# Two graph layers on eight cores: the first projection split into x W2 ahead and x W1 behind

## Chip, cores, metric

One Trainium2 chip (trn2), 8 cores, one graph of the batch on each core, no traffic between cores. The time is the device time in microseconds of the slowest core. The kernel before took 78.86 us (median of two timed runs, 78.71 and 79.02).

## What is computed

For each of 8 graphs with 1024 nodes and 256 features, in fp32:

```python
deg = sum(adj, -1)                                   # layer 0
agg = (adj @ x) / max(deg, 1e-6)
x1  = layernorm(x + relu(concat([x, agg]) @ W.T))    # W is [256, 512]: W1 for x, W2 for agg
Ah  = adj + I                                        # layer 1
dh  = rsqrt(sum(Ah, -1))
out = layernorm(x1 + relu((dh * Ah * dh.T) @ x1 @ kernel + bias))
```

The kernel uses that concat([x, agg]) W^T = x W1 + (adj (x W2)) / deg, so that x is projected first and the aggregation runs over y = x W2. The degree comes out of the same products, from two columns of ones behind y.

## The kernel before, in words

Each matrix is split into a rounded part ("hi", made by ScalarE) and the rest ("lo", made by VectorE as raw minus hi). A product of two matrices is then three TensorE products: hi hi, hi lo and lo hi. All nodes are in 8 tiles of 128 rows, the features in 2 halves f of 128. PSUM has 8 banks of 512 columns, one for each node tile t.

*Front.* SyncE issues the loads: W half 0 (both W2 and W1, 256 KB), x^T tile 0 (128 KB), W half 1 (256 KB), x^T tile 1 (128 KB), three pairs of x^T tiles (256 KB each), then four adjacency tiles (512 KB each), half of x, four more adjacency tiles, the rest. Every load has a semaphore of its own. TensorE begins with WARM = 14 products of constants (`keep_busy`), then `first_products` (L608) works on tiles 0 and 1 as their pieces come, with FILL = 10 more products of constants in the middle of it. Then tiles 2 to 7 follow, six products of 512 columns each: 256 columns of x W2 and 256 of x W1 side by side in the bank. ScalarE's `read_y` (L229) copies both halves out of the bank: y_hi, and x W1 into the tile x1. VectorE's `lower_y` (L342) makes y_lo.

*Aggregation.* `aggregate(t)` (L638) waits until adjacency tile t is split, then makes 24 products of 258 or 256 columns into bank t. The bank's x W1 has been read by then, as y_lo, which is made behind that copy, is waited for.

*Norm.* For pairs of tiles VectorE makes residual, statistics and inverse roots (`residual0`, `inverse_roots0`), ScalarE the square root and the norm (`root0`, `norm0`), and VectorE the low part of the scaled x1 (`lower_x1s`). The diagonal of the adjacency gets its identity from GpSimd and two small SyncE transfers for each tile.

*Second layer and end.* TensorE gathers in three pieces (512, 256 and 256 nodes), projects with the kernel matrix, and VectorE and ScalarE finish. In the last piece `lower_gath(2, 1)` makes 256 columns of gath_lo at once; tiles 6 and 7 are then finished side by side (`unscaled1`, `residual1`), tile 6's moments on ScalarE, tile 7's on VectorE (`finish_last`, L474). SyncE stores tile 7 (L200), then tile 6.

The order of the work is written out by hand for each engine; each engine runs its own list in order and waits on semaphores.

Of the kernel before, what the change touches and what calls it, by code (L numbers as in the profile page):

```python
# [18 lines left out]
XT_GROUPS = ((0, 1), (1, 2), (2, 4), (4, 6), (6, 8))  # L19
WARM = 14  # L20
# [8 lines left out]
def gnn_two_layers(nc, adjT, x, xT_first, xT_pairs, w, k, bias, out, out_last):  # L29
# [7 lines left out]
    with ctx:  # L37
# [14 lines left out]
        xt_raw = sb("xt_raw", [P, T, FT, P], F32, LINE)  # L52
        xt_hi = sb("xt_hi", [P, T, FT, P], F32R, LINE)
        xt_lo = sb("xt_lo", [P, T, FT, P], F32R, LINE)

        w_raw = sb("w_raw", [P, FT, 2 * F])
        w_hi = sb("w_hi", [P, FT, 2 * F], F32R)
        w_lo = sb("w_lo", [P, FT, 2 * F], F32R)
# [42 lines left out]
        w_loaded = [sem(f"w_loaded{f}") for f in range(FT)]  # L101
        xt_loaded = [sem(f"xt_loaded{g}") for g in range(len(XT_GROUPS))]
# [5 lines left out]
        w2_hi_done, w1_hi_done, w_lo_done = sem("w2_hi_done"), sem("w1_hi_done"), sem("w_lo_done")  # L108
        k_hi_done, k_lo_done = sem("k_hi_done"), sem("k_lo_done")
        xt_hi_dve, xt_hi_act, xt_lo_done = sem("xt_hi_dve"), sem("xt_hi_act"), sem("xt_lo_done")  # L110
        y_done, y_lo_done, xw1_out = sem("y_done"), sem("y_lo_done"), sem("xw1_out")
        adj_hi_done, adj_lo_done = sem("adj_hi_done"), sem("adj_lo_done")
# [7 lines left out]
        diag_placed = [sem(f"diag_placed{t}") for t in range(T)]  # L120
# [35 lines left out]

        @block.sync
        def _(sp):
            def load_xt(g):
                t0, t1 = XT_GROUPS[g]  # L160
                source = xT_first[g] if g < 2 else xT_pairs[g - 2]
                sp.dma_start(xt_raw[:, t0:t1], source).then_inc(xt_loaded[g], 16)  # L162
# [7 lines left out]
            def load_w(f):  # L170
                sp.dma_start(w_raw[:, f], w[f]).then_inc(w_loaded[f], 16)  # L171
# [50 lines left out]
        def _(act):  # L222
# [3 lines left out]
            def round_xt(g):  # L226
                t0, t1 = XT_GROUPS[g]
                act.wait_ge(xt_loaded[g], 16)
                copy(xt_hi[:, t0:t1], xt_raw[:, t0:t1]).then_inc(xt_hi_act, 1)  # L229

            def read_y(t):
# [52 lines left out]
            for f in range(FT):  # L284
                act.wait_ge(w_loaded[f], 16)
                copy(w_hi[:, f, 0:F], w_raw[:, f, 0:F]).then_inc(w2_hi_done, 1)
            for g in range(1, len(XT_GROUPS)):
                round_xt(g)
                if g >= 3:
                    read_y(g - 3)  # L290
            read_y(2)
            read_y(3)
            for t in range(TH, T - 1):
                round_adj(t - TH)
                read_y(t)
            read_y(T - 1)
            for t in range(TH - 1, T):
                round_adj(t)
# [10 lines left out]
            for f in range(FT):  # L309
# [16 lines left out]
                                 scale=rstd1[:, T - 2:T - 1]).then_inc(last_scaled_act, 1)  # L326

        @block.vector
        def _(dve):
# [3 lines left out]
            def lower_xt(g):  # L333
                t0, t1 = XT_GROUPS[g]
                minus(xt_lo[:, t0:t1], xt_raw[:, t0:t1], xt_hi[:, t0:t1]).then_inc(xt_lo_done, 1)

            def round_w1(f):
                dve.wait_ge(w_loaded[f], 16)
                nc.vector.tensor_copy(w_hi[:, f, F:2 * F], w_raw[:, f, F:2 * F]).then_inc(w1_hi_done, 1)

            def lower_w(f):
                dve.wait_ge(w2_hi_done, f + 1)  # L342
                dve.wait_ge(w1_hi_done, f + 1)
                minus(w_lo[:, f], w_raw[:, f], w_hi[:, f]).then_inc(w_lo_done, 1)

            def lower_y(t):

                dve.wait_ge(xw1_out, t + 1)
                minus(y_lo[:, t], banks[:, t, 0:F], y_hi[:, t, 0:F]).then_inc(y_lo_done, 1)

            def lower_adj(t):
                dve.wait_ge(adj_hi_done, t + 1)
# [69 lines left out]


# [79 lines left out]
            round_w1(0)  # L503
            dve.wait_ge(xt_loaded[0], 16)
            nc.vector.tensor_copy(xt_hi[:, 0], xt_raw[:, 0]).then_inc(xt_hi_dve, 1)
            dve.wait_ge(xt_hi_dve, 1)
            lower_xt(0)
            round_w1(1)
            lower_w(0)
            for g in range(1, len(XT_GROUPS)):  # L510
                dve.wait_ge(xt_hi_act, g)
                lower_xt(g)
                if g == 1:
                    lower_w(1)
                if g >= 3:
# [251 lines left out]
```

## Time and profile before

| what | us |
|---|---|
| timed runs, median (lowest, highest) | 78.86 (78.71, 79.02) |
| profiled execution, its own time | 78.45 |
| its span on the slowest core (7) | 76.7 |
| spans of the other cores | 75.5 to 76.2 |
| TensorE products, busy | 67.9 (89%) |
| VectorE, busy | 54.4 (71%) |
| ScalarE, busy | 33.8 (44%) |
| GpSimd, busy | 17.1 (22%) |

The profile shows one execution, on its slowest core. Times in rows are microseconds from the first instruction. The span leaves 78.45 - 76.7 = 1.75 us of the execution outside. A row of the timeline reads: start, duration, engine, line, operation, output <- inputs, partitions x elements, count, and in brackets the idle time of the engine before it with what ended it. PE is TensorE's products, PEld its weight loads, DVE is VectorE, ACT is ScalarE, POOL is GpSimd, SPq is SyncE's queue. L593 is the one line through which all products go, L331 that of all "lo" subtractions, L224 that of ScalarE's copies. Products are pipelined: a row's duration is longer than the distance to the next product, so paces are taken from starts.

### The profile page before, as it was taken

Reading aid. Unit: us, or ns where it says so; the run is one execution under the profiler, and the core shown is the slowest. Engines: PE = TensorE matmul, PEld = TensorE weight load, DVE = VectorE, ACT = ScalarE, POOL = GpSimd, SP = SyncE. Lnnn points to the kernel's source line nnn. Section 1 sums busy time; section 2 is a strip of 40 time slices with the busy share of each in tenths; the row PEclk is TensorE's granted clock in tenths of the full one; section 3 lists DMA queues with packets and bytes.
Section 4 is the critical chain, followed back from the end, with each engine's and each line's share of the span. In section 5 each row is a group of like instructions: output and inputs, shape, how many; then the busy total and the mean of one; then the engine's idle time right before and its main releaser. Section 6 shows DMA issues by size and latency. Waiting matters only on the chain.

```text
span 76.7 us, 1303 instructions; the slowest of 8 cores (75.5 to 76.7 us)
## 1 busy us (share of the span) xinstructions
PE 67.9 (89%) x456; PEld 62.6 (82%) x456; DVE 54.4 (71%) x170; ACT 33.8 (44%) x72; POOL 17.1 (22%) x31
## 2 busy tenths in 40 slices
PE   3999959999999999999999999999999999995000
PEld 3978548888999999999999878888999999994000
DVE  1073396399899999999994999403379972987950
ACT  6132395998964641802817215006001364336740
POOL 3000007699999896000000000000000000000000
PEclk9999999999999999999999999999999999999975
DMA  0959799999999811202201200000000020210303
GB/s 0 286 155 234 253 369 321 314 342 340 327 331 353 263 36 52 68 25 56 68 25 44 68 0 0 0 0 0 9 0 0 4 116 20 96 41 0 137 6 135
DMA packets 5766, 9.38 MB, mean 122 GB/s; under 512 B 640, under 2 KB 3328, under 8 KB 5760
## 3 DMA queue, kind: packets, MB, share of 16 engines
q1 hardware_dynamic: 5760, 9.31, 37.1%
q8 instruction: 3, 0.05, 0.2%
q14 instruction: 3, 0.02, 0.1%
HBM read 7.21 MB, written 1.05 MB: 108 GB/s over the span
## 4 chain that ended last, share of the span: by engine, by line
PE 78%; DMA 8%; ACT 3%; DVE 3%; SPq 2%; issue 1%; ACTq 0%
PE banks L593 78%; DMA xt_raw<-xT_pairs 8%; DVE u L426 1%; SPq L162 1%; SPq L171 1%; DVE xt_lo L331 1%; ACT xt_hi L224 1%; ACT squares L274 1%; ACT squares L271 1%; ACT x L325 1%; DVE rs_corr L490 0%; DVE x L431 0%; ACT rs_root L264 0%; DVE rs_recip L452 0%; DVE rstd L494 0%
## 5 line engine op out<-in xcount | busy, mean ns | idle before, releaser
L593 PE MATMUL banks<-y_hi,adj_hi 128*128 128x258 f32 x64 | 18.1, 283 | 0.0
L593 PE MATMUL banks<-y_hi,adj_lo 128*128 128x258 f32 x64 | 18.0, 281 | 0.0
L593 PE MATMUL banks<-y_lo,adj_hi 128*128 128x256 f32 x64 | 18.0, 281 | 0.0
L593 PE MATMUL banks<-adj_hi,x1s_hi 128*128 128x256 f32 (+1 forms) x48 | 15.3, 319 | 0.0
L593 PE MATMUL banks<-adj_hi,x1s_lo 128*128 128x256 f32 (+1 forms) x48 | 15.3, 319 | 0.0
L593 PE MATMUL banks<-adj_lo,x1s_hi 128*128 128x256 f32 (+1 forms) x48 | 15.3, 319 | 0.0
L593 PEld LDWEIGHTS banks<-y_lo,adj_hi 128*128 128x128 f32 x64 | 12.1, 189 | 0.0
L593 PEld LDWEIGHTS banks<-y_hi,adj_hi 128*128 128x128 f32 x64 | 12.1, 189 | 0.0
L593 PEld LDWEIGHTS banks<-y_hi,adj_lo 128*128 128x128 f32 x64 | 12.1, 188 | 0.0
L331 DVE TENSOR_TENSOR adj_lo<-adj_raw,adj_hi 128x1024 fp32r<-128x1024 f32 x8 | 10.4, 1314 | 0.8 <-ACT adj_hi L224 0.8
L593 PEld LDWEIGHTS banks<-adj_lo,x1s_hi 128*128 128x128 f32 x48 | 9.0, 188 | 0.7
L593 PEld LDWEIGHTS banks<-adj_hi,x1s_hi 128*128 128x128 f32 x48 | 9.0, 188 | 0.7
L593 PEld LDWEIGHTS banks<-adj_hi,x1s_lo 128*128 128x128 f32 x48 | 9.0, 188 | 0.7
L214 POOL TENSOR_TENSOR adj_diag<-adj_raw,ident 128x128 f32<-128x128 f32 x8 | 6.9, 858 | 10.9 <-DMA adj_raw<-adjT 10.9
L224 ACT ACTIVATE adj_hi<-adj_raw 128x1024 fp32r<-128x1024 f32 x8 | 8.3, 1068 | 1.8 <-DMA adj_raw<-adjT 1.8
L593 PE MATMUL banks<-w_hi,xt_hi 128*128 128x512 f32 x16 | 6.7, 427 | 1.0 <-DVE xt_lo L331 1.0
L251 ACT ACTIVATE x<-x,neg_mean_rstd,rs_inverse 128x256 f32<-128x256 f32 x7 | 3.9, 595 | 6.4 <-DVE neg_mean_rstd L397 6.4
L593 PE MATMUL banks<-w_hi,xt_lo 128*128 128x512 f32 x16 | 6.3, 405 | 0.0
L331 DVE TENSOR_TENSOR gath_lo<-banks,gath_hi 128x256 fp32r<-128x256 f32 (+1 forms) x6 | 3.1, 509 | 4.6 <-ACT gath_hi L224 4.4
L426 DVE SCALAR_TENSOR_TENSOR u<-banks,rs_inverse,bias_sb 128x256 f32<-128x256 f32 x8 | 3.7, 480 | 3.6 <-PE banks L593 3.6
L593 PE MATMUL banks<-w_lo,xt_hi 128*128 128x512 f32 x16 | 5.9, 391 | 0.0
L593 PE MATMUL banks<-warm 128*128 128x256 f32 x24 | 4.7, 368 | 1.2 <-DVE warm L501 1.2
(73 smaller groups left out, 114.0 us busy)
## 6 DMA issues: line engine op xcount, KB each, us to landing
adj_raw<-adjT SPq DMA_DIRECT2D x8, 512.0 KB, 11.7
x_sb<-x SPq DMA_DIRECT2D x2, 512.0 KB, 14.3
xt_raw<-xT_pairs SPq DMA_DIRECT2D x3, 256.0 KB, 6.5
out<-x SPq DMA_DIRECT2D x3, 256.0 KB, 2.0
w_raw<-w SPq DMA_DIRECT2D x2, 256.0 KB, 3.1
adj_hi<-adj_diag_hi SPq DMA_DIRECT2D x8, 64.0 KB, 1.8
adj_lo<-adj_diag_lo SPq DMA_DIRECT2D x8, 64.0 KB, 1.9
xt_raw<-xT_first SPq DMA_DIRECT2D x2, 128.0 KB, 3.8
```

The lines of the kernel that those rows point to most:

```text
L162: sp.dma_start(xt_raw[:, t0:t1], source).then_inc(xt_loaded[g], 16)
L171: sp.dma_start(w_raw[:, f], w[f]).then_inc(w_loaded[f], 16)
L214: nc.gpsimd.tensor_tensor(diag[:, t], raw[:, t, t], ident[:], ALU.add).then_inc(diag_sum, 1)
L224: return nc.scalar.activation(o, i, ACT.Copy)
L251: nc.scalar.activation(x1[:, t], x1[:, t], ACT.Identity, scale=inv[:, t, 1:2], bias=nb[:, t:t + 1]).then_inc(x1_done, 1)
L271: nc.scalar.activation(squares[:], x1[:, t], ACT.Copy, scale=-1.0 / (F * root_f), accum_out=shift_part[:]).then_inc(act_mean_done, 1)
L274: nc.scalar.activation(squares[:], x1[:, t], ACT.Square, scale=1.0 / root_f, bias=shift_part[:], accum_out=moments1[:, t, 1:2]).then_inc(a ...
L325: nc.scalar.activation(x1[:, T - 2], x1[:, T - 2], ACT.Copy, scale=rstd1[:, T - 2:T - 1]).then_inc(last_scaled_act, 1)
L331: return nc.vector.tensor_tensor(o, a, hi.bitcast(F32), ALU.subtract)
L426: nc.vector.scalar_tensor_tensor(u1[:, t % 2], proj1_bank(t), inv[:, t, 0:1], bias_sb[:], ALU.mult, ALU.add).then_inc(u1_done, 1)
L593: return nc.tensor.matmul(o, stationary, moving, start=start, stop=stop)
```

## The change

W2 and W1 are loaded as separate tiles, and x^T by halves of the features: first W2 half 0 with x^T half 0 of tiles 0 and 1 in one transfer ("head"), then x^T half 0 of tiles 2 and 3, of tiles 4 to 7, W2 half 1, x^T half 1 of tiles 0 to 3 and of tiles 4 to 7, and all of W1. TensorE makes 24 products of constants instead of 14, waits for the first two transfers to be split, makes 10 more, and then computes x W2 of all tiles (`part_of_y`, products of 256 columns). x W1 comes later as `project_own`: tiles 0 to 3 ahead of the aggregations, tiles 4 to 7 behind the first four. ScalarE first rounds all of y, then reads x W1 among the roundings of the adjacency, with root and norm of the first pair between them; VectorE rounds W1 and adjacency tile 0 itself. At the end gath_lo of the last piece is made in two halves, each tile is finished on its own, and ScalarE issues the store of tile 6.

```diff
-XT_GROUPS = ((0, 1), (1, 2), (2, 4), (4, 6), (6, 8))
-WARM = 14
+XT_GROUPS = ((0, 0, 2), (0, 2, 4), (0, 4, 8), (1, 0, 4), (1, 4, 8))
+WARM = 24
...
-            load_w(0)
-            load_xt(0)
-            load_w(1)
-            for g in range(1, len(XT_GROUPS)):
-                load_xt(g)
+            sp.dma_start(head_raw[:], head).then_inc(head_loaded, 16)
+            load_xt(1)
+            load_xt(2)
+            sp.dma_start(w2_raw[:], w2_second).then_inc(w2_loaded, 16)
+            load_xt(3)
+            load_xt(4)
+            sp.dma_start(w1_raw[:], w1).then_inc(w1_loaded, 16)
...
-            for scaled, t in ((last_scaled_dve, T - 1), (last_scaled_act, T - 2)):
-                sp.wait_ge(scaled, 1)
-                sp.dma_start(out_last[t - (T - 2)], x1[:, t]).then_inc(out_stored, 16)
+            sp.wait_ge(last_scaled_dve, 1)
+            sp.dma_start(out_last[1], x1[:, T - 1]).then_inc(out_stored, 16)
...
+            def round_y(t):
                 act.wait_ge(y_done, t + 1)
-                copy(y_hi[:, t, 0:F], banks[:, t, 0:F])
+                copy(y_hi[:, t, 0:F], banks[:, t, 0:F]).then_inc(y_hi_done, 1)
+
+            def read_xw1(t):
+
+                act.wait_ge(xw1_done, t + 1)
                 copy(x1[:, t], banks[:, t, F:2 * F]).then_inc(xw1_out, 1)
...
+            round_w2(0)
+            round_xt(0)
+            round_xt(1)
+            round_xt(2)
+            round_w2(1)
+            round_xt(3)
+            round_xt(4)
+            for t in range(T):
+                round_y(t)
+            round_adj(1)
+            read_xw1(0)
+            read_xw1(1)
+            round_adj(2)
+            read_xw1(2)
+            read_xw1(3)
+            round_adj(3)
+            read_xw1(4)
+            round_adj(4)
+            round_adj(5)
+            read_xw1(5)
+            round_adj(6)
+            root0(0)
+            read_xw1(6)
+            round_adj(7)
+            norm0(0)
+            read_xw1(7)
             act.wait_ge(k_loaded, 16)
             copy(k_hi[:], k_raw[:]).then_inc(k_hi_done, 1)
-            for g in range(len(ROOT_GROUPS)):
+            for g in range(1, len(ROOT_GROUPS)):
                 root0(g)
                 norm0(g)
...
+            act.wait_ge(last_scaled_act, 1)
+            act.dma_start(out_last[0], x1[:, T - 2]).then_inc(out_stored, 16)
...
+            def lower_last_gath(i):
+
+                half = slice(i * P, (i + 1) * P)
+                at = cols(T - 2 + i)
+                dve.wait_ge(g_hi_done, 3 * FT)
+                minus(gath_lo[:, 1, at], gath_bank(2, 1)[:, half], gath_hi[:, 1, at]).then_inc(g_lo_done, 1)
...
+            lower_w2(0)
+            for g in range(3):
                 lower_xt(g)
+            lower_w2(1)
+            lower_xt(3)
+            lower_xt(4)
+            dve.wait_ge(w1_loaded, 16)
+            nc.vector.tensor_copy(w1_hi[:], w1_raw[:]).then_inc(w1_hi_done, 1)
+            lower_y(0)
+            dve.wait_ge(w1_hi_done, 1)
+            minus(w1_lo[:], w1_raw[:], w1_hi[:]).then_inc(w1_lo_done, 1)
+            for t in range(1, 4):
                 lower_y(t)
+            dve.wait_ge(adj_loaded[0], 16)
+            nc.vector.tensor_copy(a_hi[:, :, cols(0)], raw[:, 0]).then_inc(adj_hi_first, 1)
+            lower_y(4)
+            lower_adj(0)
+            for t in range(5, T):
+                lower_y(t)
+            for t in range(1, 6):
+                lower_adj(t)
             residual0(0)
-            lower_adj(TH + 2)
+            lower_adj(6)
             inverse_roots0(0)
-            lower_adj(TH + 3)
+            lower_adj(7)
...
-            lower_gath(2, 1)
+            lower_last_gath(0)
+            lower_last_gath(1)
             shift1(2)
-            for step in (unscaled1, residual1):
-                for t in range(6, 8):
-                    step(t)
+            for t in range(6, 8):
+                unscaled1(t)
+                residual1(t)
...
+            def part_of_y(t, f):
+
+                o = banks[:, t, 0:F]
+                mm(o, xt_hi[:, f, t], w2_hi[:, f], start=f == 0)
+                mm(o, xt_hi[:, f, t], w2_lo[:, f])
+                last = mm(o, xt_lo[:, f, t], w2_hi[:, f], stop=f == FT - 1)
+                if f == FT - 1:
+                    last.then_inc(y_done, 1)
+
+            def project_own(t):
+
+                pe.wait_ge(y_lo_done, t + 1)
+                o = banks[:, t, F:2 * F]
+                for f in range(FT):
+                    mm(o, xt_hi[:, f, t], w1_hi[:, f], start=f == 0)
+                    mm(o, xt_hi[:, f, t], w1_lo[:, f])
+                    last = mm(o, xt_lo[:, f, t], w1_hi[:, f], stop=f == FT - 1)
+                last.then_inc(xw1_done, 1)
...
             def aggregate(t):
-                pe.wait_ge(adj_hi_done, t + 1)
                 pe.wait_ge(adj_lo_done, t + 1)
+                pe.wait_ge(xw1_out, t + 1)
...
             keep_busy(WARM)
-            first_products()
-            for g, (t0, t1) in enumerate(XT_GROUPS):
-                for t in range(max(t0, 2), t1):
-                    pe.wait_ge(xt_lo_done, g + 1)
-                    for f in range(FT):
-                        mm(banks[:, t], xt_hi[:, t, f], w_hi[:, f], start=f == 0)
-                        mm(banks[:, t], xt_hi[:, t, f], w_lo[:, f])
-                        last = mm(banks[:, t], xt_lo[:, t, f], w_hi[:, f], stop=f == FT - 1)
-                    last.then_inc(y_done, 1)
+            pe.wait_ge(w2_lo_done, 1)
+            pe.wait_ge(xt_lo_done, 2)
+            keep_busy(FILL)
+            for g, (f, t0, t1) in enumerate(XT_GROUPS):
+                pe.wait_ge(w2_lo_done, f + 1)
+                pe.wait_ge(xt_lo_done, g + 1)
+                for t in range(t0, t1):
+                    part_of_y(t, f)
+            pe.wait_ge(w1_lo_done, 1)
+            for t in range(TH):
+                project_own(t)
             pe.wait_ge(ones_ready, 1)
             for t in range(T):
                 aggregate(t)
+                if t + TH < T:
+                    project_own(t + TH)
...
-            for t in last_pair:
+            for i, t in enumerate(last_pair):
                 mm(proj1_bank(t), gath_hi[:, 1, cols(t)], k_hi[:, 1])
                 mm(proj1_bank(t), gath_hi[:, 1, cols(t)], k_lo[:, 1])
-            pe.wait_ge(g_lo_done, 3 * FT)
-            for t in last_pair:
+                pe.wait_ge(g_lo_done, 3 * FT + i)
                 mm(proj1_bank(t), gath_lo[:, 1, cols(t)], k_hi[:, 1], stop=True).then_inc(proj1_done, 1)
```

## Rows read from the trace of the kernel before

**Rows 1.** Spans of the cores: the slowest and one of the fast ones.
```profile
core 4: 75.5 us, clock 0.986
core 7: 76.7 us, clock 0.982
```
**Rows 2.** Chain that ended last, core 7, in order of time: start, duration, what.
```profile
2.58 6.39 DMA xt_raw<-xT_pairs
...
8.99 0.64 ACT xt_hi L224
...
9.66 0.70 DVE xt_lo L331
...
10.40 59.59 PE banks L593 x419
```
**Rows 3.** The same chain on core 4: its stretch on TensorE.
```profile
5.04 63.85 PE banks L593 x441
```
**Rows 4.** Timeline of TensorE's products on core 7, from the start to the aggregation.
```profile
1.19 3.35 PE L593 MATMUL banks<-warm 128*128 128x256 f32 x14 [1.19 <-DVE warm L501]
...
5.55 1.39 PE L593 MATMUL banks<-warm 128*128 128x256 f32 x10
...
8.56 0.85 PE L593 MATMUL banks<-w_lo,xt_hi 128*128 128x512 f32 x3
...
10.74 0.39 PE L593 MATMUL banks<-w_lo,xt_hi 128*128 128x512 f32 x1
...
18.47 0.39 PE L593 MATMUL banks<-w_hi,xt_lo 128*128 128x512 f32 x1
```
**Rows 5.** Timeline, TensorE, core 7: first and last of the 192 aggregation products.
```profile
18.70 0.28 PE L593 MATMUL banks<-y_hi,adj_hi 128*128 128x258 f32 x1
...
41.46 0.28 PE L593 MATMUL banks<-y_hi,adj_lo 128*128 128x258 f32 x1
```
**Rows 6.** Timeline, TensorE, core 4: first aggregation product.
```profile
17.61 0.28 PE L593 MATMUL banks<-y_hi,adj_hi 128*128 128x258 f32 x1
```
**Rows 7.** Timeline of core 7: ScalarE, VectorE and GpSimd in the front.
```profile
3.65 0.42 ACT L224 ACTIVATE w_hi<-w_raw 128x256 fp32r<-128x256 f32 x1 [1.63 <-DMA w_raw<-w]
...
4.12 0.29 DVE L505 CAST xt_hi<-xt_raw 128x256 fp32r<-128x256 f32 x1 [0.18 <-DMA xt_raw<-xT_first]
4.45 0.43 DVE L331 TENSOR_TENSOR xt_lo<-xt_raw,xt_hi 128x256 fp32r<-128x256 f32 x1
...
11.69 0.65 POOL L214 TENSOR_TENSOR adj_diag<-adj_raw,ident 128x128 f32<-128x128 f32 x1 [10.17 <-DMA adj_raw<-adjT]
...
15.10 1.23 DVE L331 TENSOR_TENSOR adj_lo<-adj_raw,adj_hi 128x1024 fp32r<-128x1024 f32 x1 [0.52 <-ACT adj_hi L224]
```
**Rows 8.** Timeline, VectorE, core 7: the last lower parts of the scaled x1.
```profile
47.35 0.88 DVE L414 SCALAR_TENSOR_TENSOR x1s_lo<-x,rs_inverse,x1s_hi 128x256 fp32r<-128x256 f32 x2
```
**Rows 9.** Timeline of core 7, the end.
```profile
69.09 0.42 DVE L331 TENSOR_TENSOR gath_lo<-banks,gath_hi 128x256 fp32r<-128x256 f32 x1
...
69.63 1.09 ACT L280 ACTIVATE x<-x,neg_mean_rstd,rstd 128x256 f32<-128x256 f32 x2 [0.56 <-DVE neg_mean_rstd L471]
69.69 0.40 PE L593 MATMUL banks<-k_hi,gath_lo 128*128 128x256 f32 x2
70.01 0.88 DVE L426 SCALAR_TENSOR_TENSOR u<-banks,rs_inverse,bias_sb 128x256 f32<-128x256 f32 x2 [0.42 <-PE banks L593]
70.81 0.75 DVE L431 SCALAR_TENSOR_TENSOR x<-u,x 128x256 f32<-128x256 f32 x2
...
71.59 0.43 DVE L436 BATCH_NORM_STATS2 stats<-x 128x6 f32<-128x256 f32 x1
...
72.43 0.29 ACT L264 ACTIVATE rs_root<-moments,eps 128x2 f32<-128x2 f32 x1
...
73.47 0.51 ACT L325 ACTIVATE x<-x,rstd 128x256 f32<-128x256 f32 x1 [0.35 <-DVE rstd L494]
...
73.91 0.99 SPq L200 DMA_DIRECT2D out_last<-x  x2
```

More of the change, by code:

```diff
@@ L26, with gnn_two_layers @@
 LN_EPS = 1e-5
-def gnn_two_layers(nc, adjT, x, xT_first, xT_pairs, w, k, bias, out, out_last):
+def gnn_two_layers(nc, adjT, x, head, xT_pair, xT_quads, w2_second, w1, k, bias, out, out_last):
     ctx = ExitStack()
@@ L51, in gnn_two_layers @@
         ident = sb("ident", [P, P])
[L52 to L58, printed above, removed]
+        xt_raw = sb("xt_raw", [P, FT, T, P], F32, LINE)
+        head_raw = sb("head_raw", [P, F + 2 * P], F32, LINE)
+        xt_hi = sb("xt_hi", [P, FT, T, P], F32R, LINE)
+        xt_lo = sb("xt_lo", [P, FT, T, P], F32R, LINE)
+        w2_raw = sb("w2_raw", [P, F])
+        w2_hi = sb("w2_hi", [P, FT, F], F32R)
+        w2_lo = sb("w2_lo", [P, FT, F], F32R)
+        w1_raw = sb("w1_raw", [P, FT, F])
+        w1_hi = sb("w1_hi", [P, FT, F], F32R)
+        w1_lo = sb("w1_lo", [P, FT, F], F32R)
         y_hi = sb("y_hi", [P, T, F + ONES], F32R, LINE)
@@ L99, in gnn_two_layers @@
         banks = ctx.enter_context(nc.psum_tensor("banks", [P, 8, 512], F32))
-        w_loaded = [sem(f"w_loaded{f}") for f in range(FT)]
-        xt_loaded = [sem(f"xt_loaded{g}") for g in range(len(XT_GROUPS))]
+        head_loaded, w2_loaded, w1_loaded = sem("head_loaded"), sem("w2_loaded"), sem("w1_loaded")
+        xt_loaded = [head_loaded] + [sem(f"xt_loaded{g}") for g in range(1, len(XT_GROUPS))]
+        half_loaded = [head_loaded, w2_loaded]
+        diag_placed = [sem(f"diag_placed{t}") for t in range(T)]
         adj_loaded = [sem(f"adj_loaded{t}") for t in range(T)]
@@ L119, in gnn_two_layers @@
         x1_last, x1s_hi_last = sem("x1_last"), sem("x1s_hi_last")
-        diag_placed = [sem(f"diag_placed{t}") for t in range(T)]
         diag_sum, diag_hi_done, diag_done = sem("diag_sum"), sem("diag_hi_done"), sem("diag_done")
@@ L155, in moments1_count, with xt_group, xt_source @@
             return min(t + 1, T - 1)
+        def xt_group(tile, g):
+            f, t0, t1 = XT_GROUPS[g]
+            return tile[:, f, t0:t1]
+        def xt_source(g):
+            if g == 0:
+                return head_raw[:, F:F + 2 * P].rearrange("p (t q) -> p t q", t=2)
+            return xt_group(xt_raw, g)
+        w2_halves = [head_raw[:, 0:F], w2_raw[:]]
         @block.sync
@@ L606, in keep_busy @@
                     mm(banks[:, 7, 0:F], warm[:, 0:P], warm[:], start=True, stop=True)
-            def first_products():
-                def part(t, f, left, right, last=False):
-                    return mm(banks[:, t], left[:, t, f], right[:, f], start=f == 0 and left is xt_hi and right is w_hi,
-                              stop=last)
-                pe.wait_ge(w2_hi_done, 1)
-                pe.wait_ge(w1_hi_done, 1)
-                pe.wait_ge(xt_hi_dve, 1)
-                part(0, 0, xt_hi, w_hi)
-                pe.wait_ge(xt_lo_done, 1)
-                part(0, 0, xt_lo, w_hi)
-                keep_busy(FILL)
-                pe.wait_ge(w2_hi_done, 2)
-                pe.wait_ge(w1_hi_done, 2)
-                part(0, 1, xt_hi, w_hi)
-                part(0, 1, xt_lo, w_hi)
-                pe.wait_ge(xt_hi_act, 1)
-                part(1, 0, xt_hi, w_hi)
-                part(1, 1, xt_hi, w_hi)
-                pe.wait_ge(w_lo_done, 1)
-                part(0, 0, xt_hi, w_lo)
-                pe.wait_ge(xt_lo_done, 2)
-                part(1, 0, xt_lo, w_hi)
-                part(1, 1, xt_lo, w_hi)
-                pe.wait_ge(w_lo_done, 2)
-                part(0, 1, xt_hi, w_lo, True).then_inc(y_done, 1)
-                part(1, 0, xt_hi, w_lo)
-                part(1, 1, xt_hi, w_lo, True).then_inc(y_done, 1)
             def aggregate(t):
-                pe.wait_ge(adj_hi_done, t + 1)
                 pe.wait_ge(adj_lo_done, t + 1)
+                pe.wait_ge(xw1_out, t + 1)
                 for j in range(T):
@@ L748, in one_graph @@
             "x": x[b].reshape(2, TH, P, F).transpose(0, 2, 1, 3),
-            "xT_first": xT[:2],
-            "xT_pairs": xT[2:].reshape(T // 2 - 1, 2, P, FT, P).transpose(0, 2, 1, 3, 4),
+            "head": np.concatenate([w[1, 0], xT[0, :, :2].reshape(P, 2 * P)], axis=1),
+            "xT_pair": xT[0, :, 2:4],
+            "xT_quads": np.stack([xT[f, :, t0:t1] for f, t0, t1 in XT_GROUPS[2:]]),
         }
```

104 lines of the change are left out of this document (38 added, 66 removed).

## The prediction, made before the changed kernel ran

> **What bounds the kernel now.** I read the spans first, then the chain of waits, then the timelines of the front and of the end. The slowest core ends 1.2 us behind a fast one [rows 1], and the granted clock does not explain it. The chain does: on core 7 it runs through the first transfer of an x^T pair, its rounding, its subtraction, and from 10.40 us through TensorE alone for 59.59 us [rows 2]. On core 4 it enters TensorE at 5.04 us and stays for 63.85 us [rows 3]. So from the front to the last product no engine but TensorE matters, and nothing that makes VectorE or ScalarE freer between the two pays. What can change the time is (a) when the first aggregation could start if all projections lay ahead of it, (b) the price of the products, (c) the end behind TensorE.
>
> **(a) and (b), the front on core 7.** Before: TensorE finishes tiles 0 and 1 at 8.56 + 0.85 = 9.41 us and idles until 10.40 [rows 2, 4]. Then 36 products of 512 columns go at (18.47 - 10.74)/34 = 0.2274 us each, and the aggregation begins at 18.70 [rows 4, 5].
>
> After: the seven transfers ahead of the adjacency have the sizes of before in the order of before (256, 128, 256, 128, 256, 256, 256 KB), from SyncE's queue alone, so I let each land where it did. The first one, now W2 half 0 with x^T of two tiles, is there at 3.65, the second at about 4.1 [rows 7]. ScalarE rounds W2 (0.42), VectorE subtracts three blocks of 256 columns (0.43 each, the next starting some 0.08 before the last ends): 3.65 + 0.42 + 3 x 0.43 - 0.1 = 5.3 us. That is not late: 24 products of constants run until then. Their pace is (3.35 - 0.41)/13 = 0.226 us at first and (1.39 - 0.28)/9 = 0.123 us from 5.55 on [rows 4] (0.41 and 0.28 as lengths of one product, read from single rows of that kind). If the pace changes at 5.55 again, 24 of them end at 1.19 + 19 x 0.226 + 5 x 0.123 = 6.1; if it changes as soon as 4.54, at 5.6. I take 6.0. The other ten end at 6.0 + 10 x 0.123 = 7.2 us, on every core, also where the first transfer is 0.6 us later.
>
> Then come 24 products of 256 columns (x^T half 0), and 24 more that need the fifth transfer. That transfer is the one of the chain: with the same rounding and subtraction of 512 columns it is ready at 10.40. The price of a 256-column product: the 192 of the aggregation go at (41.46 - 18.70)/191 = 0.1192 us [rows 5]. Two of them cost 0.238 where one of 512 columns costs 0.2274, so splitting is not free. The first 24 end at 7.2 + 2.9 = 10.1, just ahead of 10.40. The 72 left over take 72 x 0.1192 = 8.58 against 36 x 0.2274 = 8.19 before: **+0.4 us**. That some of the 72 stand between aggregations does not matter: all are done before the last aggregation ends. The bounds: at half of a 512-column product (0.1137) the term is 0, at the pace of the constants (0.123) it is +0.7.
>
> The Trainium skill ("TensorE: Matmul & The Clock Gate", Back-to-back issue gap) puts a warm product at N/2.4 ns plus about 2.5 ns, so that halving costs only that small constant. By it the 72 would take 7.86 us against 7.77, +0.1 instead of +0.4, and the sum below would come out 0.3 us lower. The rows are longer than this rule for both sizes, and I keep the rows.
>
> On a core without the wait the balance is worse: from 7.2 us, 96 x 0.1192 = 11.4 us put the aggregation's equivalent start at 18.65, against 17.61 on core 4 [rows 6]: +1.0 us. Core 7 comes to 18.70 + 0.4 = 19.1. So the cores move together, and the slowest stays core 7, or whichever has the late transfer.
>
> **The wait that could replace the one removed: adjacency tile 0.** In the new order `aggregate(0)` follows 24 of the x W1 products: TensorE reaches it at 10.40 + 0.1 + 48 x 0.1192 = 16.2 us. It waits for the split of adjacency tile 0, now VectorE's alone, and that is the end of a list. x^T's last block ends at 10.40 + 0.6 = 11.0; the cast of W1 (512 columns, by rows between 0.29 and twice that; 0.5) 11.5; y_lo of tile 0 (0.43) 11.9; W1's lower part (0.70, as the 512-column subtraction [rows 2]) 12.6; three more y_lo 13.7; the cast of the tile's 1024 columns; y_lo of tile 4; the subtraction (1.23 [rows 7]). A 1024-column cast on VectorE is not in the trace: between 0.29 (the 256-column one) and 4 x 0.29 = 1.18; subtractions go 0.43 to 1.23 from 256 to 1024 columns, so the same ratio gives 0.29 x 2.9 = 0.85, which I take. Sum: 13.7 + 0.85 + 0.4 + 1.23 = 16.2. The tile itself has landed by 11.69 [rows 7]. That is a tie: stall 0, between 0 (even at 0.29) and +0.6 (cast 1.18, and the rest of the list 0.3 late). Behind it only the y_lo of tiles 5 to 7 are due, at a rate TensorE doesn't reach.
>
> The Trainium skill ("VectorE: DVE Perf Modes", The perf-mode tier table) says that an fp32 copy inside SBUF runs at two elements a cycle where a tensor_tensor runs at one. The cast would then be about 0.29 + 3 x 0.13 = 0.7 us, an estimate from the rows' slopes and that rule, and the split would be ready 0.15 us ahead of TensorE; the sum is the same.
>
> **What costs or gains nothing.** Root and norm of the first pair between ScalarE's copies: ScalarE waits there for VectorE's variance, with `read_xw1(6)`, the last rounding and `read_xw1(7)` queued behind it. Pair 0 is aggregated at about 16.2 + 2 x 2.9 + 0.7 = 22.7 us, and TensorE needs the read of tile 6 only before `aggregate(6)`, at 16.2 + 6 x 2.9 + 4 x 0.7 = 36: that leaves VectorE over 13 us for one pair's residual and the subtractions ahead of it. Nor does the earlier norm free TensorE: the last lower parts of x1 end at 47.35 + 0.88 = 48.2 [rows 8], and the gather that begins at 41.6 needs them six steps of 1.4 us later, at 50.0. The chain has no wait there [rows 2]. The load order behind the seventh transfer and the diagonal's transfers on SyncE's queue do not change.
>
> **(c) The end.** The two halves of gath_lo (128 columns, about 0.29 each) let tile 6's last product start near 69.57 instead of 69.69, so `unscaled1(6)` begins 0.12 earlier than 70.01 [rows 9]. But now each residual waits for the one result just made, so VectorE loses the overlap twice (0.05 to 0.1 each): tile 7's statistics begin at about 71.57, against 71.59. ScalarE gets tile 6 near 70.75 instead of 71.2, though its norm of the pair before, 1.09 us from 69.63 and now a little later, ends only at 70.8. The root then waits for VectorE's moments and starts near 72.25 instead of 72.43: -0.15, which carries to the last scaling at 73.47. Then the store: SyncE issues two in 0.99 us from 73.91 [rows 9], the second only after the first, near 74.3; ScalarE has its tile at 73.98 and can issue at 74.05 with nothing queued behind it: -0.25. Together **-0.4 us**, between -0.6 and +0.3 (a store on a queue that this kernel has not used before may be slower to start than the issue time it saves; no row shows one).
>
> **Sum against the profiled execution:** 78.45 + 0.4 + 0 - 0.4 = 78.45 us, no change. The two timed runs lie 0.26 and 0.57 above that execution; their median with no change is 78.86. I forecast **78.8 us**, with 78.1 to 79.6 for this case.
>
> **Rivals.**
>
> 1. *VectorE becomes the bound in front of the first aggregation (slower).* Two casts come to VectorE ahead of the split that TensorE waits for, ahead of it W1, which lands late. For it: my sum is a tie, and VectorE has no idle time in the list. Against: at mid prices it costs nothing. From the point where the two casts together take 0.3 us more than I took, or the seventh transfer is over 0.5 us late, each further us is one of TensorE's. With both at their ends: +0.6 + 0.5 = 1.1, so 79.9 us; with TensorE's 256-column products at 0.123 as well, 80.2.
> 2. *The splitting costs nothing and the front gets shorter (faster).* Products at 0.1137 (-0.4), and the end at its better bound (-0.2): 78.2 us. For it: the paces of 512 columns differ too, so 0.1192 need not hold in the front. Against: constants of 256 columns go at 0.123.
> 3. *The late transfer comes earlier.* The chain hangs on where the fifth transfer lands; core 4 did not wait for it. If the new tiles' shapes let all cores have it by 8.3 us, TensorE streams from 7.2 and the slowest core is at 18.65, with rival 2's price at 18.1: 78.86 - 0.6 - 0.4 - 0.4 = 77.4 us, or 77.1 with the better end. Against: sizes and order are the same.
> 4. *The change doesn't do what it says:* the first pair's root, waiting in ScalarE's list, blocks the reads of x W1. It decides only if VectorE needs more than those 13 us for the pair's variance; each us beyond counts, and with two it is 80.8 us. Nothing speaks for it.
>
> **How the numbers follow.** Forecast 0.60; rival 1 0.15; rival 2 0.12; rival 3 0.11; rival 4 0.02. The range from 77.5 to 79.9 leaves out about 0.08 below (most of rival 3) and 0.08 above (half of rival 1, rival 4). A measurement of this kernel tells about 2%, 1.6 us, from no change: under 77.3 is faster (rival 3 with a good end, and what I don't see: 0.10), over 80.4 slower (rivals 1 and 4 at their ends: 0.07), within 0.83.
>
> **What would show it.** Right: TensorE's first real product at about 7.2 us on all cores; 256-column projections at 0.119; the second 24 beginning near 10.4 on the slowest core and without a wait on others; `aggregate(0)` near 16.2 with at most 0.3 us ahead of it; last aggregation product near 41.9; the last SyncE wait some 0.25 us shorter. Wrong: the constants ending before 6.5 us or after 8, an idle stretch of TensorE over 0.5 us before the aggregation put down to the adjacency's subtraction, fast cores still 1 us ahead of the slowest, or the store from ScalarE landing later than 76.2.

## The result, and the profile after

The changed kernel takes 79.47 us (median), the kernel before beside it on the same chip 78.69 us: a ratio of 1.012 (1.009 to 1.0151), so 0.9 us slower (0.012 x 78.69). In a later group of runs it was 79.43 beside 79.12, 1.0071 (1.0033 to 1.0109): the changed kernel repeats, the kernel before moves by up to 0.6 us between the groups (78.60 to 79.22). The range (77.5 to 79.9) holds the time, and the difference is below 2%; but the forecast was no change, and the interval (1.009 to 1.0151) excludes that. The profiled execution took 79.45 us, 1.75 of it outside the span as before, so it stands 1.0 us above the one of before.

The spans of the slowest and of the fastest core (with the mean granted clock), against [rows 1]:

```profile
core 1: 77.7 us, clock 0.981
...
core 5: 76.4 us, clock 0.979
```

Mean over the cores, the span went from 75.84 to 77.06 us, by 1.2, on the slowest core by 1.0. But the fastest core is still 1.3 us ahead of the slowest (76.4 against 77.7), as it was before (75.5 against 76.7).

The chain of waits on core 1 (start, length, what), against [rows 2] and [rows 3]:

```profile
1.19 15.25 PE banks L638 x106
16.44 0.11 issue
16.55 54.05 PE banks L638 x405
...
70.63 0.49 DVE u L465
```

No transfer is left in it: TensorE runs from its first product of constants to the end, with one small gap ahead of the first aggregation. On the other cores the chain is alike. That means that every product in TensorE's list is now on the path, the 34 of constants too.

TensorE's timeline on core 1: all constants, the first real product, the first of the aggregation, its last one and the first of the gather, against [rows 4, 5]:

```profile
1.19 6.62 PE L638 MATMUL banks<-warm 128*128 128x256 f32 x34 [1.19 <-DVE warm L540]
7.64 0.28 PE L638 MATMUL banks<-w_hi,xt_hi 128*128 128x256 f32 x1
...
16.55 0.36 PE L638 MATMUL banks<-y_hi,adj_hi 128*128 128x258 f32 x1
...
42.22 0.28 PE L638 MATMUL banks<-y_hi,adj_lo 128*128 128x258 f32 x1
42.33 0.40 PE L638 MATMUL banks<-adj_hi,x1s_hi 128*128 128x512 f32 x1
```

Real work begins at 7.64 us (7.00 to 7.79 over the cores). The last product of the aggregation stands at 42.22, on the slowest core before at 41.46 [rows 5]: +0.76 us by then (+1.0 in the mean of the cores, 41.74 against 40.74).

VectorE's timeline of the same core shows how the two lists meet at the first aggregation, the last part of x^T first, then the cast and the subtraction of adjacency tile 0:

```profile
8.77 1.29 DVE L365 TENSOR_TENSOR xt_lo<-xt_raw,xt_hi 128x512 fp32r<-128x512 f32 x2 [0.84 <-ACT xt_hi L239]
...
13.72 0.96 DVE L556 CAST adj_hi<-adj_raw 128x1024 fp32r<-128x1024 f32 x1
...
14.94 1.51 DVE L365 TENSOR_TENSOR adj_lo<-adj_raw,adj_hi 128x1024 fp32r<-128x1024 f32 x1
```

The first row is two subtractions, of the fifth transfer's block and of the sixth's: on this core the fifth had landed by 8.10 and was ready at about 9.46 (8.77 and a 512-column subtraction), a microsecond before TensorE reached its products, at 7.64 + 24 x 0.12 = 10.52. The last row ends at 16.45. TensorE would have been there at 7.64 + 72 x 0.12 = 16.28 and began at 16.55, 0.27 late; on core 6 it was 0.09 late, on the six others not at all (8.64 us, 72 x 0.12, from the first real product to the aggregation).

The end on core 1, against [rows 9]:

```profile
69.44 0.38 ACT L239 ACTIVATE gath_hi<-banks 128x256 fp32r<-128x256 f32 x1 [0.49 <-PE banks L638]
69.85 0.49 DVE L365 TENSOR_TENSOR gath_lo<-banks,gath_hi 128x128 fp32r<-128x128 f32 x2
70.63 0.48 DVE L465 SCALAR_TENSOR_TENSOR u<-banks,rs_inverse,bias_sb 128x256 f32<-128x256 f32 x1 [0.21 <-PE banks L638]
71.14 0.43 DVE L470 SCALAR_TENSOR_TENSOR x<-u,x 128x256 f32<-128x256 f32 x1
71.49 0.48 DVE L465 SCALAR_TENSOR_TENSOR u<-banks,rs_inverse,bias_sb 128x256 f32<-128x256 f32 x1
72.00 0.42 DVE L470 SCALAR_TENSOR_TENSOR x<-u,x 128x256 f32<-128x256 f32 x1
72.46 0.43 DVE L475 BATCH_NORM_STATS2 stats<-x 128x6 f32<-128x256 f32 x1
73.20 0.29 ACT L285 ACTIVATE rs_root<-moments,eps 128x2 f32<-128x2 f32 x1 [0.45 <-DVE moments L479]
74.24 0.51 ACT L357 ACTIVATE x<-x,rstd 128x256 f32<-128x256 f32 x1 [0.35 <-DVE rstd L533]
74.56 0.35 DVE L537 TENSOR_SCALAR x<-x,rstd 128x256 f32<-128x256 f32 x1 [0.29 <-DVE rstd L533]
74.78 0.39 ACTq L360 DMA_DIRECT2D out_last<-x  x1
74.94 0.33 SPq L215 DMA_DIRECT2D out_last<-x  x1
```

The starts of VectorE's four rows are 0.51, 0.35 and 0.51 apart: the residual (L470) waits for the u just made, where the old order put the other tile's u between them. ScalarE's root waits for VectorE's moments of tile 7 (the bracket in its row). What the root waits for, ScalarE's last sum for tile 6 and VectorE's moments of tile 7, first on core 7 before, then on core 1 after:

```profile
72.05 0.18 DVE L440 BATCH_NORM_AGGREGATE moments<-stats 128x2 f32<-128x6 f32 x1
72.21 0.19 ACT L274 ACTIVATION_READ_ACCUMULATOR squares<-x,shift_part 128x1 f32 x1
...
72.56 0.19 ACT L295 ACTIVATION_READ_ACCUMULATOR squares<-x,shift_part 128x1 f32 x1
72.92 0.18 DVE L479 BATCH_NORM_AGGREGATE moments<-stats 128x2 f32<-128x6 f32 x1
```

Before, ScalarE's sum came last (72.40, the root at 72.43 [rows 9]), and the moments were there at 72.23. After, the sum is there at 72.75 and the moments come last, at 73.10. And tile 7's scaling, the last VectorE row, starts 0.29 us after the inverse root that it needs.

To compare ends apart from what the front did, I take each core's times from the start of its last gath_hi copy (the first row above; 68.68 on core 7 before), mean over the 8 cores:

| us after gath_hi's start | statistics, tile 7 | root | stores issued | end of span |
|---|---|---|---|---|
| before | 2.91 | 3.75 | 5.24, both from SyncE | 7.87 |
| after | 3.02 | 3.76 | 5.34 and 5.50 | 8.10 |

The new end gains nothing in any of these columns. gath_hi itself starts at 68.97 against 67.97 (mean of the cores): that whole 1.0 us is from the front. The profile's table of transfers has the two stores of after on core 1 with 128 KB each and 2.0 and 2.3 us from issue to landing (median, last column):

```profile
out_last<-x ACTq DMA_DIRECT2D x1, 128.0 KB, 2.0
out_last<-x SPq DMA_DIRECT2D x1, 128.0 KB, 2.3
```

Before, on core 7, the two took 1.8.

### The profile page after: what moved, and what is told of

Its sections match the earlier page's. It is cut to its first block, busy times and chain, and to the rows that moved or that the text cites. A ratio compares the mean times of both kernels' runs of the same rounds, so it can differ in the third digit from the quotient of the medians.

```text
span 77.7 us, 1423 instructions; the slowest of 8 cores (76.4 to 77.7 us)
## 1 busy us (share of the span) xinstructions
PE 69.6 (90%) x514; PEld 67.0 (86%) x514; DVE 55.4 (71%) x171; ACT 33.3 (43%) x72; POOL 17.7 (23%) x31
## 4 chain that ended last, share of the span: by engine, by line
PE 89%; DVE 5%; issue 1%
PE banks L638 89%; DVE u L465 1%; DVE x L470 1%; DVE stats L475 1%; DVE x L537 0%; DVE rs_corr L529 0%; DVE warm L540 0%; DVE rstd L533 0%; DVE moments L479 0%; DVE rs_value L485 0%; DVE rs_recip L491 0%; DVE shift L517 0%; DVE x L520 0%
## 5 line engine op out<-in xcount | busy, mean ns | idle before, releaser
L365 DVE TENSOR_TENSOR adj_lo<-adj_raw,adj_hi 128x1024 fp32r<-128x1024 f32 x8 | 10.6, 1354 | 0.4 <-ACT adj_hi L239 0.4
L638 PE MATMUL banks<-w_hi,xt_lo 128*128 128x256 f32 x32 | 9.1, 283 | 0.0
L638 PE MATMUL banks<-w_lo,xt_hi 128*128 128x256 f32 x32 | 9.0, 283 | 0.0
L638 PE MATMUL banks<-w_hi,xt_hi 128*128 128x256 f32 x32 | 9.0, 283 | 0.0
L638 PE MATMUL banks<-warm 128*128 128x256 f32 x34 | 6.6, 379 | 1.2 <-DVE warm L540 1.2
L638 PEld LDWEIGHTS banks<-warm 128*128 128x128 f32 x34 | 6.4, 290 | 1.2 <-DVE warm L540 1.2
L239 ACT ACTIVATE adj_hi<-adj_raw 128x1024 fp32r<-128x1024 f32 x7 | 7.3, 1060 | 0.0
L365 DVE TENSOR_TENSOR gath_lo<-banks,gath_hi 128x256 fp32r<-128x256 f32 (+2 forms) x7 | 3.1, 457 | 4.6 <-ACT gath_hi L239 4.4
```

The lines of the kernel that those rows point to most:

```text
L239: return nc.scalar.activation(o, i, ACT.Copy)
L365: return nc.vector.tensor_tensor(o, a, hi.bitcast(F32), ALU.subtract)
L638: return nc.tensor.matmul(o, stationary, moving, start=start, stop=stop)
```

## The experiments

Theory: three parts make the 0.9 us: halving the products (+0.4, as predicted), ten constants that now stand on the path, and an end that gives nothing. Rivals: the front is limited by transfers, whatever the constants do; the new end is itself slower; the wait at the first aggregation, or the root between ScalarE's copies, costs it. The runs came in three groups, each with the kernel before beside it on the same chip (78.6, 79.22 and 79.12 us), so ratios are compared within a group first.

### Without the ten constants behind the first wait

```diff
             pe.wait_ge(xt_lo_done, 2)
-            keep_busy(FILL)
```

> The changed kernel without the ten products of constants behind the first wait. Theory (the constants stand on the path of every core, since TensorE waits for no data behind them): the first real product comes 1.2 us earlier, near 6.4 us, and as the second half of x^T is ready near 9.5 us, at most 0.2 us of it is lost to a wait; 78.3 to 78.6 us against 79.47 for the changed kernel, just below the kernel before (ratio about 0.995). Rival (the front is bound by the transfers, the constants only fill a hole): no change, 79.4 us, ratio 1.01.

79.05 us, ratio 1.0046 (1.0007 to 1.0084): 0.42 us below the changed kernel's 79.47, and 0.37 below the changed kernel with the old end in the same group (79.42, next section). So the ten cost some 0.4 us, less than expected (79.05 where 78.3 to 78.6 was written). Core 6, the slowest (77.4 us), shows why; the chain of waits there:

```profile
2.58 6.52 DMA xt_raw<-xT_quads
...
9.12 0.64 ACT xt_hi L239
...
9.79 0.70 DVE xt_lo L365
...
10.62 59.78 PE banks L638 x453
```

This is the chain of before [rows 2] again, transfer, rounding and subtraction, 0.22 us later. Where the constants end sooner, the fifth transfer takes the path back on the cores where it is late. So the constants' 1.2 us (10 x 0.12) can give at most what that transfer leaves.

### The new end on the kernel before, and the old end on the changed one

```diff
-            lower_gath(2, 1)
+            lower_last_gath(0)
+            lower_last_gath(1)
...
-            for step in (unscaled1, residual1):
-                for t in range(6, 8):
-                    step(t)
+            for t in range(6, 8):
+                unscaled1(t)
+                residual1(t)
...
-                sp.dma_start(out_last[t - (T - 2)], x1[:, t]).then_inc(out_stored, 16)
+            sp.dma_start(out_last[1], x1[:, T - 1]).then_inc(out_stored, 16)
...
+            act.dma_start(out_last[0], x1[:, T - 2]).then_inc(out_stored, 16)
```

(with the two loops and waits of TensorE that belong to it; the other kernel has the same edit backwards.)

> The kernel before with the new end alone. Theory (no gain): 78.7 to 78.9 us, ratio 1.000 to 1.003. Rival (the prediction's -0.4 us): 78.3 us, ratio 0.995.

> The changed kernel with the end of the kernel before: gath_lo in one piece, both tiles finished side by side, both stores from SyncE. Theory (the new end is no gain, read from the traces: 6.89 us from the last product's start to the end of the span before, 7.04 after): 79.3 us, ratio about 1.01. Rival (the prediction's: the new end saves 0.4 us and something else costs more): 79.9 us, ratio about 1.017.

The new end alone: 78.45 us, ratio 0.9999 (0.9958 to 1.0039). The changed kernel with the old end: 79.42 us, 1.0102 (1.0053 to 1.015), against 79.47 and 1.012. Both say that exchanging the end is worth nothing that these intervals can tell, for better or worse. The timeline of the new end alone, on its slowest core (4), where gath_hi starts at 68.57:

```profile
71.59 0.43 DVE L444 BATCH_NORM_STATS2 stats<-x 128x6 f32<-128x256 f32 x1
...
72.33 0.30 ACT L263 ACTIVATE rs_root<-moments,eps 128x2 f32<-128x2 f32 x1 [0.45 <-DVE moments L448]
...
73.88 0.33 SPq L199 DMA_DIRECT2D out_last<-x  x1
73.91 0.37 ACTq L327 DMA_DIRECT2D out_last<-x  x1
```

Statistics 3.02 us after gath_hi, root 3.76, stores 5.31 and 5.34: in this kernel as in the changed one, the statistics come 0.11 later and the root at the old moment.

### ScalarE's store alone, on the kernel before

```diff
+            act.wait_ge(last_scaled_act, 1)
+            act.dma_start(out_last[0], x1[:, T - 2]).then_inc(out_stored, 16)
```

(SyncE keeps tile 7's store.)

> The kernel before with one edit of the end alone: ScalarE issues the store of tile 6. Theory (two stores side by side land later than one behind the other, 2.0 to 2.3 us against 1.7 to 2.0): 0 to -0.1 us, ratio 0.999 to 1.000. Rival (the prediction's: the second store starts 0.25 us earlier and so it ends): ratio 0.997.

78.98 us, 0.9976 (0.9943 to 1.001): not told from nothing. In the traces the span ends 7.71 us after gath_hi instead of 7.87, a gain of 0.16 where I had 0.25; the stores are issued at 5.24 and 5.33.

### The halves alone, on the kernel before

```diff
-                    for f in range(FT):
-                        mm(banks[:, t], xt_hi[:, t, f], w_hi[:, f], start=f == 0)
+                    for at in (slice(0, F), slice(F, 2 * F)):
+                        for f in range(FT):
+                            mm(banks[:, t, at], xt_hi[:, t, f], w_hi[:, f, at], start=f == 0)
...
```

The 36 products of 512 columns of tiles 2 to 7 become 72 of 256; nothing else moves.

> The kernel before with the 36 projection products of tiles 2 to 7 cut into 72 of 256 columns, same loads, same order of the tiles. Theory (two products of 256 columns take 0.24 us, one of 512 takes 0.227): 36 x 0.0125 = +0.45 us, 79.1 us, ratio 1.006. Rival (halving costs only a small constant of 2.5 ns a product): +0.1 us, ratio 1.001.

> As b_split (the kernel before with 72 projection products of 256 columns for 36 of 512), once more, since the first gave +0.4 us in its chain of waits and 1.013 in its times. Theory (+0.43 us on TensorE's chain, and nothing else): ratio 1.005. Rival (a second cost beside the products' pace): ratio above 1.01.

79.66 us, 1.0133 (1.0077 to 1.019, few runs), and on the other chip 79.44, 1.0054 (1.0009 to 1.0099). The intervals share 1.008 to 1.010; the trace is sharper. The chain of waits on core 4 of the first:

```profile
10.22 60.01 PE banks L593 x455
```

From the data wait on, 60.01 us of TensorE against 59.59 [rows 2]: +0.42 us for 36 splits. Core 6 of this run and cores 0, 1 and 5 of the second, which wait for the same data, show 60.01 or 60.02.

### 14 constants in front instead of 24

```diff
-WARM = 24
+WARM = 14
```

> The changed kernel with 14 instead of 24 products of constants ahead of the first wait; the ten behind it stay. Theory (all 34 stand on the path): the first 14 end near 4.3 us, the data of the first products is ready near 5.5, the ten behind it end at 6.8 to 7.3 us instead of 6.9 to 7.6: 79.1 us against 79.47, ratio about 1.007. Rival (the ten more are needed to bring the products to their full pace): the first real products go at half the pace for up to 1 us, 79.8 us, ratio 1.015.

80.64 us, 1.0165 (1.0115 to 1.0216), 1.2 us slower than the changed kernel. The theory, by which TensorE stands still there without loss, fell. TensorE's timelines on two cores:

```profile
core 1 of [0, 1, 2, 3, 4, 5, 6, 7], span 78.9 us
...
1.19 3.36 PE L638 MATMUL banks<-warm 128*128 128x256 f32 x14 [1.19 <-DVE warm L540]
5.68 2.48 PE L638 MATMUL banks<-warm 128*128 128x256 f32 x10 [1.14 <-DVE xt_lo L365]
7.96 0.41 PE L638 MATMUL banks<-w_hi,xt_hi 128*128 128x256 f32 x1
...
core 2 of [0, 1, 2, 3, 4, 5, 6, 7], span 77.1 us
...
5.50 1.42 PE L638 MATMUL banks<-warm 128*128 128x256 f32 x10 [1.11 <-DVE xt_lo L365]
6.75 0.28 PE L638 MATMUL banks<-w_hi,xt_hi 128*128 128x256 f32 x1
```

Both cores idle 1.1 us. Behind it core 1 goes on with the slow pace of its first constants, at 0.21 to 0.23 us a product, core 2 at 0.12. Five of the eight cores (0, 1, 3, 5, 7) go slowly, on core 1 until 10.1 us, and they end later: 77.7 to 78.9 us against 76.6 to 77.3. So the ten more constants in front, which bridge this gap, pay; the ten behind the wait, where TensorE has data, don't.

### The first pair's root moved back

```diff
             round_adj(6)
-            root0(0)
             read_xw1(6)
             round_adj(7)
-            norm0(0)
             read_xw1(7)
...
-            for g in range(1, len(ROOT_GROUPS)):
+            for g in range(len(ROOT_GROUPS)):
```

> The changed kernel with root and norm of the first pair moved back behind the rounding of the kernel matrix. Theory (TensorE never waits for ScalarE there): 79.45 us, no change against the changed kernel, ratio 1.012. Rival (ScalarE, stuck in front of the root, makes later readings late): 79.2 us or less.

> As a_root_back (root and norm of the first pair back behind the rounding of the kernel matrix), now beside the changed kernel on the same chip. Theory (no wait of TensorE hangs on it): the same time within 0.2 us. Rival (the earlier root costs or gains): 0.3 us or more between the two.

79.48 us, 1.0027 (0.9995 to 1.006); repeated beside the changed kernel on one chip 79.63, 1.0081 (1.0043 to 1.0119), where that one had 79.43 and 1.0071 (1.0033 to 1.0109). For the repeat of the changed kernel I had written:

> The changed kernel once more, on the chip of the three runs beside it, as their measure. Both theories: 79.4 to 79.5 us, since all its cores are bound by TensorE from the first constant on; the ratio is 1.003 to 1.012, as the kernel before moves with its transfers.

The two intervals overlap, and the medians are 0.2 us apart: no cost and no gain of the root in between can be told.

### A third order: feature halves of W, 512 columns kept

Theory: if the price is in the halves and in the constants, an order that also starts from one feature half of x^T, but keeps W2 and W1 side by side, should be faster than both. It takes the old end, 18 constants in front, none behind, and lets VectorE round adjacency tile 0. In its second form the split of that tile goes ahead of all of y_lo.

```diff
-XT_GROUPS = ((0, 1), (1, 2), (2, 4), (4, 6), (6, 8))
-WARM = 14
+XT_GROUPS = ((0, 0, 2), (0, 2, 6), (0, 6, 8), (1, 0, 4), (1, 4, 8))
+WARM = 18
...
+                    mm(banks[:, t], xt_hi[:, f, t], w_hi[:, f], start=f == 0)
...
+            lower_adj(0)
+            for t in range(T):
                 lower_y(t)
```

> A third order, built from the kernel before: W is loaded by feature halves as before, x^T by feature halves as in the changed kernel (W half 0, then all of x^T half 0, then W half 1 and x^T half 1, transfers of the same seven sizes); all products keep their 512 columns; 18 products of constants, none behind the first wait; VectorE rounds adjacency tile 0; the end is that of before. Theory (with 768 KB landed, 24 products of 512 columns can run, twice the work of either kernel, so TensorE no longer idles ahead of the fifth transfer, and the price of the 256-column products is not paid): the first aggregation near 17.0 us on the slowest core against 18.7, minus up to 0.7 us for the third transfer or for the split of adjacency tile 0: 77.5 us, ratio 0.985 to 0.99. Rival (the front is bound by VectorE and ScalarE as much as by TensorE): ratio 1.00.

> The third order (c_halves) with adjacency tile 0 split by VectorE ahead of all y_lo, in the 2.4 us in which it was idle. Theory (TensorE waited 0.35 to 0.66 us ahead of the first aggregation for that split alone): these waits go, 0.4 us less than c_halves, ratio 0.990 to 0.992. Rival (the y_lo, now later, take its place): ratio 0.996.

The first form: 78.91 us, 0.9958 (0.9917 to 1.0), where 77.5 was expected, with waits for the third transfer on five cores and, of 0.35 to 0.66 us, for the adjacency's split. The second: 78.43 us, 0.9944 (0.9906 to 0.9982), between the theory and its rival, the fastest version by its ratio, 0.4 us under the kernel before, and 1.0 under the changed one in that group (79.43). The times do not tell the two forms apart, and as the order differs from the changed kernel in several things at once, it prices none of them alone. What still holds it is in the chain of waits of its slowest core (5, 76.4 us), and, in TensorE's timelines, in the start of the first aggregation on core 0 (75.0 us) and on core 5:

```profile
1.64 5.45 DMA xt_raw<-xT_quads
...
8.61 5.06 PE banks L590 x21
...
13.70 0.38 ACT y_hi L228
14.08 0.28 ACT x L228
```

Chain above, timelines below:

```profile
core 0 of [0, 1, 2, 3, 4, 5, 6, 7], span 75.0 us
...
16.82 0.28 PE L590 MATMUL banks<-y_hi,adj_hi 128*128 128x258 f32 x1
...
core 5 of [0, 1, 2, 3, 4, 5, 6, 7], span 76.4 us
...
18.26 0.28 PE L590 MATMUL banks<-y_hi,adj_hi 128*128 128x258 f32 x1
```

On core 5 the third transfer lands at 7.09 us; TensorE then runs a stretch from 8.61, and from 13.70 the chain is ScalarE's pair of copies for each tile, 0.68 us a tile (the last two rows of the chain are the first pair). The first aggregation, behind all 48 products of 512 columns, starts at 18.26; on core 0 at 16.82 (before: 18.70 on core 7 and 17.61 on core 4 [rows 5, 6]).

## Why the prediction was wrong, step by step

**Held.** TensorE is what bounds the kernel, and the front is what the change moves. The halves: +0.4 predicted, +0.42 in the chain of the halves alone; 0.12 us for 256 columns against 0.1192. The Trainium skill ("TensorE: Matmul & The Clock Gate", Back-to-back issue gap) has a formula, stated for an isolated product, that gave +0.1 for the same step. The chain is against that, and the measurement decides; of the two runs' times only the first's interval leaves +0.1 out. The root between the copies: 0 predicted, none measured. The first aggregation at 16.2, measured 15.64 to 16.55, is partly luck: 16.2 was reckoned from the fifth transfer, ready at 10.40, and TensorE came there from constants that ended late.

**The step that failed: the end, -0.4 us.** Measured: 0 by exchanging it in either direction, and +0.2 from gath_hi on between the two profiles (8.10 against 7.87). Each link of that sum was too good:

- "VectorE loses the overlap twice (0.05 to 0.1 each)" and is even at tile 7's statistics: they come 0.11 us later (3.02 against 2.91). The first `unscaled1` did begin 0.14 earlier after gath_hi (1.19 against 1.33), but from there to the statistics VectorE needs 1.83 us instead of 1.58.
- The root "-0.15": 0 (3.76 against 3.75). ScalarE's sum does come 0.41 earlier, as the prediction meant (3.31 against 3.72 after gath_hi). But VectorE's moments, which were 0.17 ahead of it, come 0.11 later (3.66 against 3.55), and the root starts 0.10 behind them, where 72.25 leaves some 0.04. Even with unmoved moments the root could have gained only 0.1.
- The store "-0.25": 0.16 at most, with the old order of VectorE (7.71 against 7.87). With the new order it is eaten: both stores are issued 0.07 to 0.1 us later than the first one was before (5.31 to 5.34 against 5.24).

**A term mis-sized: the front, +0.4 us.** On the slowest core it is +0.76 by the end of the aggregation, last product at 42.22 where 41.9 was written. I let the constants end at 7.2 us on every core, so that they would hide behind the fifth transfer. The first real product is at 7.00 to 7.79. With paces of 0.226 and 0.12 the turn of the pace lies between 1.19 + 16 x 0.226 = 4.8 us and 1.19 + 24 x 0.226 = 6.6 us, on five cores later than the 4.54 to 5.55 that I allowed. Real work on core 1 thus starts 0.44 late; the transfer came early there and hid nothing. The ten behind the wait cost some 0.4 us by the run without them.

**The cores do not move together.** In the front the fast cores were to lose 1.0 us and the slowest 0.4. The spans grew by 1.2 in the mean and by 1.0 on the slowest core, and the sign "fast cores still 1 us ahead of the slowest" came true (76.4 against 77.7): late transfers no longer set the cores apart, but the start of the real work does, 7.00 to 7.79 us.

**A tie that went a little the wrong way.** The wait for adjacency tile 0 cost 0.27 us on core 1, 0.09 on core 6, 0 elsewhere, inside its bounds (0 to 0.6). The split took 0.96 + 1.51 us there, where I had 0.85 and 1.23. Rival 1 named the time nearest to the result, 79.9, but its mechanism is not what made it: the six cores that do not wait there end 1.1 us later on average (77.0 against 75.87). Rival 3's effect is seen on every core, since no transfer is waited for, though the fifth transfer had landed by 8.3 us on four cores only (ScalarE begins to round it at 8.46 to 8.76 on cores 3, 4, 6 and 7). Its sum takes 0.4 off once too often: 78.86 - 0.6 - 0.4 is 77.9, not 77.4. Its gain did not follow, as real work begins later than the 7.2 us that it counts from: 7.64 + 0.27 + 96 x 0.12 = 19.4 for the equivalent start of the aggregation on core 1, where it had 18.65.

**The sum of the runs.** Halves 0.42, ten constants 0.4, end 0: 0.8 us, against the 0.94 of the first comparison (0.012 x 78.69) and the 0.56 of the second (0.0071 x 79.12). This adds parts measured on kernels with different slowest cores, and is a reckoning rather than a proof. It leaves out the 0.2 us behind gath_hi, which neither end removes. In other words, the data wait ahead of 10.40 us [rows 2] did go, and what took its place, constants and dearer products, is longer than it was.

**Open.** With the changed front the time from gath_hi to the end is longer whichever end is used (8.07 with the old, 8.10 with the new, against 7.87 and 7.91). With the old end the stores are issued as before, at 5.24, and land later; why, no run here tells. With the new end 0.16 us of the 0.19 is the later of the two issues, 5.50 against 5.34, and that is VectorE's start of tile 7's scaling 0.29 us after its inverse root. Why it starts so late is not settled either: the gap is on all eight cores of the changed kernel and in neither kernel with only the new front or only the new end.

## What to carry to other kernels

A stretch of filler products is free only while a wait behind it is longer; when a change removes that wait, count each filler at its full length, on the core where the data is early, up to the next wait. A gain on one of two engines that meet is worth at most the lead that the other has: read both arrivals at the meeting (here the root, with ScalarE's sum and VectorE's moments) before an earlier start is carried through to the end. Before columns are halved, price both shapes from the same trace.

## What the hardware showed that I had not expected

**Behind a gap some cores go on at half the pace, and the clock column does not show it.** In the run with 14 constants these took 3.35 or 3.36 us on seven cores, 0.226 us each, and TensorE then idled 0.67 to 1.27 us at about 5 us. Behind the gap 256 columns took 0.213 us in the real products of five cores, up to 9.2 to 10.6 us, and 0.12 on three cores. So the gap did not slow anything: on the five the slow pace of the start lasted on. The windows of core 1 (length, TensorE busy and products, granted clock, share and rate of transfers):

```profile
5.70:8.00 2.30, 2.30 (x11) 1.00 0.91 205
8.00:10.00 2.00, 2.00 (x11) 1.00 1.03 255
10.20:12.00 1.80, 1.80 (x17) 1.00 0.97 315
```

The granted clock is 1.00 in all three, with nearly twice the products per microsecond in the last (9.4 against 5.5). 256 columns in 0.213 us are 1.2 GHz, the lower of the two levels. The Trainium skill ("TensorE: Matmul & The Clock Gate", Back-to-back issue gap) states a cold product at N/1.2 ns, 213 ns for 256 columns: the rows agree to the nanosecond. What decides which way a core goes is open: cores 0 and 6 had the same constants (3.35 and 3.36 us) and nearly the same gap (0.67 and 0.69 us) and went different ways. Core 2, whose constants took 3.20 us, had turned to the faster pace ahead of its gap and kept it.

**The 1024-column cast has no single price.** It took 0.75 to 0.98 us over the eight cores of the changed kernel (mean 0.87, where the rows had given 0.85), and 0.69 or 0.70 on every core in the third order's second form. With the rule from the Trainium skill ("VectorE: DVE Perf Modes", The perf-mode tier table) the prediction had estimated 0.7, which the faster of the two confirms. What slows the others, no run here tells.

**What a second queue saves at the issue of two stores is partly lost at their landing.** On core 1 of the changed kernel they took 2.0 (ScalarE's) and 2.3 us (SyncE's), on core 4 of the new end alone 2.4 and 2.1; SyncE's pair took 1.7 to 1.8 on every core before. With ScalarE's store alone exchanged, SyncE's took 1.7 to 1.8 and ScalarE's 1.9 to 2.1, so the later of the two paid 0.1 to 0.4 us of what the second queue saved at the issue. But the second queue is not the only cause of a late landing: SyncE's pair alone took 2.0 to 2.1 with the changed front, up to 2.2 in the first run of the halves alone, and up to 2.3 in the third order's second form.
